# Moving the first layer norm's scaling behind the QK copies in ScalarE's order of a decoder kernel

**Trace summary.** One profiled execution on the slowest core, in us unless ns is written; L12 is line 12 of the kernel. 1 busy time (PEld: TensorE's weight loads), 2 busy tenths in 40 slices (PEclk: granted clock), 3 DMA queues, 4 the chain that ended last, 5 costly groups with the idle time before them and its releaser, 6 DMA issues.

```text
span 996.1 us, 31655 instructions
## 1 busy us (share of the span) xinstructions
PE 890.7 (89%) x11877; PEld 661.9 (66%) x11966; DVE 606.8 (61%) x1340; ACT 486.2 (49%) x810; POOL 526.7 (53%) x660
## 2 busy tenths in 40 slices
PE   4799999999997687899989888899999999999995
PEld 3566666667665354656656576687787878787783
DVE  4767778677675445776767667455555555555552
ACT  3567677677666356455555544233333333333331
POOL 2556657557555334387777767543444434353442
PEclk9999999999997789788888999999999999999998
DMA  9112443443435643444445323332323323232221
GB/s 288 52 45 54 112 114 81 108 114 80 117 104 117 161 154 101 130 150 146 162 149 166 116 65 88 83 76 49 50 46 54 50 44 53 47 51 49 50 34 22
DMA packets 133198, 92.97 MB, mean 93 GB/s; under 512 B 75712, under 2 KB 114112, under 8 KB 132928
## 3 DMA queue, kind: packets, MB, share of 16 engines
q1 hardware_dynamic: 119760, 73.10, 26.3%
q0 software_dynamic: 13296, 17.83, 10.3%
HBM read 54.65 MB, written 37.32 MB: 92 GB/s over the span
## 4 chain that ended last, share of the span: by engine, by line
PE 62%; DVE 10%; DMA 6%; ACT 6%; issue 5%; POOL 4%; SPq 3%; another core or an unknown queue 1%; DVEq 0%; POOLq 0%; ACTq 0%
PE pair L951 18%; PE pair L965 9%; PE pair L967 7%; PE pair L644 4%; PE pair L666 3%; PE pair L680 3%; PE pair L822 3%; DMA o_scr<-On 2%; DMA STG<-wup_in 2%; POOL sm L1571 2%; PE pair L617 2%; DVE SD L1147 2%; PE pair L693 2%; ACT PT L1348 2%; PE pair L836 2%
## 5 line engine op out<-in xcount | busy, mean ns | idle before, releaser
L951 PE MATMUL pair<-XTs,WU 128*128 128x128 bf16 x3408 | 285.5, 220 | 12.8 <-issue 6.0
L951 PEld LDWEIGHTS pair<-XTs,WU 128*128 x3408 | 238.6, 98 | 82.3 <-issue 19.3
L1608 POOL DMA_INDIRECT out_d<-XB x71 | 115.4, 1625 | 212.6 <-DVE XB L1313 189.0
L1484 ACT ACTIVATE Hf<-pair 128x512 f32<-128x512 f32 x142 | 84.8, 598 | 222.6 <-PE pair L951 210.7
L965 PE MATMUL pair<-WD,Hh 128*128 x479 | 181.6, 380 | 0.0
L1304 DVE CAST Hh<-Hf 128x512 bf16<-128x512 f32 x142 | 64.5, 454 | 172.4 <-ACT Hf L1484 158.9
L967 PE MATMUL pair<-WD,Hl 128*128 x568 | 155.0, 273 | 5.3 <-issue 0.5
L1529 POOL TENSOR_SCALAR_AFFINE_SELECT PT<-PT 128x512 f32<-128x512 f32 (+1 forms) x96 | 74.7, 792 | 56.5 <-ACT PT L1342 51.1
L1306 DVE TENSOR_TENSOR Hl<-Hf,Hh 128x512 bf16<-128x512 f32 x142 | 99.8, 703 | 4.9
L1037 DVE TENSOR_REDUCE mxn<-pair 128x4 f32<-128x1024 f32 x64 | 75.3, 1218 | 26.7 <-PE pair L625 26.6
L1147 DVE TENSOR_TENSOR SD<-pair,SD 128x1024 f32<-128x1024 f32 x48 | 58.7, 1223 | 51.5 <-ACT SD L1426 28.7
(11 more groups left out here) (241 smaller groups left out, 1804.3 us busy)
## 6 DMA issues: line engine op xcount, KB each, us to landing
XB<-xs_scr SPq DMA_DIRECT2D x71, 130.0 KB
STG<-wup_in SPq DMA_DIRECT2D x32, 256.0 KB, 4.5
q_scr<-SPL SPq DMA_DIRECT2D x16, 512.0 KB, 4.2
STG<-wdn_in SPq DMA_DIRECT2D x32, 256.0 KB, 2.7
o_scr<-On SPq DMA_DIRECT2D x32, 128.0 KB, 4.1
Mm<-o_scr SPq DMA_DIRECT2D x16, 256.0 KB, 2.8
CnT<-ctxt_in SPq DMA_DIRECT2D x16, 256.0 KB, 4.2
CX<-ctx_in SPq DMA_DIRECT2D x16, 256.0 KB
```

The lines of the kernel that those rows point to most:

```text
L951: t = e.matmul(upb(j, k)[:, 128 * (fm % 4):128 * (fm % 4) + 128], WU[:, bass.ds(reg[j] * 4096 + off, 128)], XTs[:, r, hx, dk, :], start=n ...
L1484: e.activation(Hf[:, r, hs], upb(j, k), ACT.Gelu).then_inc(gel.sem, 1)
L1608: e.indirect_dma_start(out=out, out_offset=bass.IndirectOffsetOnAxis(ap=XS[:, i % NX, 256:257].bitcast(I32), axis=0), in_=Yf[:, i % NY, :] ...
```

**Old kernel.**

- median of 3 runs: 999.52 us (997.93 to 1003.5)
- the profiled execution's own time: 997.93 us
- its span in the profile: 996.1 us
- PE (TensorE) busy: 890.7 us, 89%
- DVE (VectorE) busy: 606.8 us, 61%
- ACT (ScalarE) busy: 486.2 us, 49%
- POOL (GpSimd) busy: 526.7 us, 53%
- the exponentials of T0, mean of one: 1029 ns, 64 of them
- the layer norm's scaling into xn, median of one: 594 ns, 32 of them, 7.0 to 255.0 us

**Task.**

```python
x = x + _L0_attn_ref(_layernorm(x, axis=-1), L0_attn_W_qkv, L0_attn_W_out)          # causal, 16 heads of 16
x = x + _L0_xattn_ref(_layernorm(x, axis=-1), ctx_1024, ctx_1024, ifgate_w, ifgate_b, outnorm_w)  # mLSTM, 8 heads of 32
x = x + _L0_ffn_ref(_layernorm(x, axis=-1), router_w, router_b, expert_up, expert_down)  # 8 experts, top 2

def _layernorm(x, axis=-1, eps=1e-05):
    m = jnp.mean(x, axis=axis, keepdims=True)
    v = jnp.var(x, axis=axis, keepdims=True)
    return (x - m) / jnp.sqrt(v + eps)
```

**Patch.** In each iteration of the attention loop the step `A0n` of batch i+2 stands three places later: behind `QK` and `A6s` in place of ahead of `QK`. On ScalarE the two activations that write `xn` now follow the three copies of Q and K and stand ahead of the exponentials of `T0`'s second half. Nothing else differs.

```diff
@@ attn_steps
             yield "A0s", i + 2, 0
         if ok(i):
             yield "S1", i, 1
             yield "split", 2 * i, 0
-        if ok(i + 2):
-            yield "A0n", i + 2, 0
         if ok(i + 1):
             yield "QK", i + 1, 0
         if i == B:
...
         if ok(i - 4):
             yield "A6s", i - 4, 0
+        if ok(i + 2):
+            yield "A0n", i + 2, 0
         if i == -2:
             yield "weights", 0, 0
         if ok(i - 1):
             yield "T0", i - 1, 1
```

**After the run.** New time over old: 1.0115, so slower.

The changed kernel takes 1009.11 us (median of 4 runs, 1007.66 to 1016.15) against 999.25 us for the kernel before (4 runs, 997.93 to 1003.5). The ratio is 1.0115 with a 95% interval of 1.008 to 1.015: some 8 to 15 us slower, 9.9 us by the medians of four. Over all 32 executions of the changed kernel, from 1006.36 to 1017.20 us, the median is 1011.2 us. The ratio of 1.0115, which is 11.5 us, lies nearer to that than to the median of four. The profiled execution took 1013.71 us, its span is 1012.0 us.

The account below looks back on a forecast made before the run. The round of TensorE, ScalarE and VectorE was taken to bound the attention loop: 12 steps at 1.05 us, 12.6 us, less some 2 us given back and about 1 us at the start, 9 to 10 us more: 1009 us, range 1003 to 1014.

Parts of the forecast that it names:

- the old place was free: ScalarE ahead of the Q copy: the two activations take 1.09 us, 1.32 us idle follows, so moving them removes nothing.
- the new place was on the round: ScalarE ahead of T0's second-half exponentials: no slack, so the V projection, needing the first one's banks, starts about 1.05 us late.
- the idle time ahead of the V copy was no slack: ScalarE's 0.66 us idle there is a wait for the V projection, so it moves along instead of absorbing.
- The size per iteration: Attention loop: each step that normalises one of batches 4 to 15 becomes 1.05 us longer.
- The count: Attention loop: 12 steps, those that normalise batches 4 to 15, pay the delay, 12.6 us in sum.
- What is given back: Steps where the wait for GpSimd's row ends last: 1.43 us idle in one, smaller in three, together some 2 us.
- the gain at the start: Start of the attention loop: statistics come late and the Q copy waits behind them; about 1 us is won.

**Why the prediction was right.**

The change makes the kernel slower by 9.9 us, from 999.25 to 1009.11 us, and 1009 us was predicted. The main cause: in the attention loop the exponential that frees a pair of PSUM banks comes 0.97 us later, and TensorE, whose projection to V needs that pair and stands on the chain that sets the pace, now waits for it 0.94 us in each of 13 iterations, 12.2 us in all, where it did not wait before. With the scaling put between the two exponentials, so that only the first one is on time again, the kernel took 999.77 us. In what follows an undisturbed iteration is one with a granted clock of 1.00 and no late chunk of the expert weights in its chain of waits.

- That the old place was free held. It was read from ScalarE's idle time ahead of the Q copy, 1.32 us behind the scaling and 2.55 us where there is none. With the scaling gone from there the idle time is 2.55 us and the Q copy comes no sooner; with the scaling done twice there the kernel took 999.62 us, and 0.34 us of idle was still left.
- That the new place was on the round, through the V projection's wait for its banks, held. The V projection started 0.38 us behind the start of the scores ahead of it, and starts 1.35 us behind it now. With the scaling done twice at the new place the distance is 2.33 us, an undisturbed iteration grows from 18.42 to 19.39 to 20.36 us, and the kernel took 1027.94 us.
- That the idle time ahead of the V copy was no slack, as it is a wait for the late projection itself, held: 0.66 us in both kernels. It is slack once the projection is on time: with the scaling behind both exponentials that idle time was used up and the kernel took 999.13 us.
- The size per iteration was put at 1.05 us and measured 0.97 us. The pair of activations covers 1.09 us, but the next activation starts 0.99 us behind its start, as neighbours on ScalarE overlap by some 0.1 us; the start-to-start distance was the number to take.
- The count was put at 12 iterations and is 13: the one of the start-up, which scales batch 3, pays too.
- What is given back was put at 2 us over four iterations. One gave back all of it: where a weight chunk was late, and ended the wait, the late exponential cost nothing, so that the lag of the changed kernel's Q copies behind those of before stayed at 8.15 us after 8.28. The three others, in which ScalarE had idled 0.2 to 0.4 us for the second layer norm's statistics from GpSimd, gave back almost nothing, as the lag still grew by 0.90 us and more there.
- The step that was wrong is the gain at the start. About 1 us was forecast, since the Q copy of iteration 1 stood behind a late scaling. There was none: the Q copy of iteration 1 came at 39.99 us and not before 39.38. TensorE's next matmul behind that QK projection started at 38.68 us, so the Q copy could have come at most 0.7 us sooner than 39.38. And two iterations earlier the moved scaling of batch 1 came at 17.57 in place of 13.79 us, which brought the transposed x of that batch out at 19.87 in place of 17.81 us. That the start-up lost the 0.6 us is not shown, since the kernel with the scaling doubled at the old place has the start-up of before and had that Q copy at 40.01 us.

Of these misses only the size per iteration made the forecast too high, by 1.0 us. The other three made it too low: the count by 1.0, what is given back by 0.9 and the start by 1.6 us. So the forecast of 9 to 10 us is some 2.4 us short of the loop: 13 iterations with one given back whole, 12 times 0.96, and 0.6 us from the start make the 12.0 us by which the loop ends later in the traces (287.38 less 275.35). That 1009 us met the median of four executions to 0.1 us is luck; over all 32 executions the changed kernel's median is 1011.2 us, about 12 us above the kernel before, as the loop says. The traces differ by 15.9 us, the rest of which lies in the mLSTM stage at a granted clock of 0.84 in place of 0.87, and is no effect of the order that any run here ties to it.

**What to carry to other kernels.**

Idle time ahead of an instruction is slack for what stands ahead of it only if another engine sets its start and that engine does not wait in turn for what the work delays; so work belongs ahead of a copy that waits, and not ahead of an instruction that another engine waits for. Where PSUM banks rotate, look for the instruction whose read-out frees the pair that TensorE wants next, and put nothing in front of it: the same microsecond in each iteration cost some 12 us in all ahead of the first exponential, and nothing measurable behind it or in the old place. The Trainium skill says, in PSUM — Partial Sum Buffer, section Summary: rules for kernel authors, to evacuate PSUM promptly because 2 MiB is tight; here all eight banks rotate as four pairs, and a read-out that was 0.97 us late stopped TensorE for 0.94 us.

**What the runs showed of the hardware.**

A 256 KB chunk of weights, staged in the background, is slow to land now and then: 4.5 us is the median of the kernel before, and those that set the length of an iteration took 5.3 to 5.8 us. At a granted clock of 1.00 such a landing stretched an iteration of 18.4 us to 19.5 and to 19.7 us. Four others came to between 21.0 and 21.6 us, and in each of them the granted clock was 0.92 as well, with TensorE busy 1.6 to 1.7 us longer for the same number of matmuls. In one early iteration with no chunk in its chain of waits, with the scaling doubled in the old place, a clock of 0.91 went with as much: 18.38 us in place of 16.77 us, with 16.45 us of busy time in place of 14.83 us. The same iteration, the one from 182.17 us in the kernel before, had the late chunk in the three kernels too that took no longer than that one, and two of them had a second. The lower clock came in none of the iterations of the kernel before and in one, one and three of theirs. So in single traces the position reached after twelve iterations strayed by 2.6 to 6.7 us against the kernel before, with no difference in the medians of ten runs, while an undisturbed iteration repeats to 0.01 us (18.41 or 18.42). Two of the traced executions, 3.6 and 2.6 us late at that position, took 997.23 and 997.75 us, no more than the 997.93 us of the kernel before. With nearly 2 us of idle time of TensorE in every iteration the granted clock was 0.92 over four of twelve, each some 1.5 us longer than the rest; why these four is not shown.
